# Four-chunk norms, fetched expert weights and a re-staged state-space layer in a four-layer transformer kernel

### What is the reference?

```python
def _layernorm(x, axis=-1, eps=1e-05):
    m = jnp.mean(x, axis=axis, keepdims=True)
    v = jnp.var(x, axis=axis, keepdims=True)
    return (x - m) / jnp.sqrt(v + eps)
...
def _rmsnorm(x, w):
    rms = jax.lax.rsqrt(jnp.mean(x * x, axis=-1, keepdims=True) + EPS)
    return w * x * rms
```

### Which lines change?

Norms: the variances of four chunks are made side by side, each by a matmul of 32 columns into its own 32 partitions of one PSUM tile; one logarithm and one exponential serve four chunks; a matmul with a row of ones then spreads each chunk's row over 128 partitions in PSUM, from which VectorE scales; of the shifts ScalarE takes three in four. The root-mean-square norms scale in the same VectorE instruction. Experts: the weights of layers 1 and 2 are fetched by the routing stage (`Fetched`), and the rows of routing weights are written to DRAM and read back by DMA, broadcast over the partitions, into a ring of four tiles. State-space layer: the input stage runs all convolutions first and the softplus in groups of four chunks; the first decays are made at its end; the scan loads its tokens four windows of eight steps at a time; the diagonal blocks are made on GpSimd; the output stage keeps three chunks loaded and adds one chunk late. Routing computes its two halves one after the other.

```diff
@@ -146,102 +146,125 @@
...
-            def variance(c, par):
...
-                pe.matmul(var_ps[par][:, :], ones_over_d[:, :], sq[par][:, :], start=True, stop=True).then_inc(var_done, 1)
...
+            def variances(h):
+                pe.wait_ge(squared, SIDE * (h + 1))
+                for j in range(SIDE):
+                    mm = pe.matmul(var_ps[h][32 * j:32 * j + 32, :], ones_over_d[:, 0:32], sq[j][:, :], start=True, stop=True)
+                mm.then_inc(var_done, 1)
...
+                for j in range(SIDE):
+                    r = slice(32 * j, 32 * j + 32)
+                    pe.matmul(wide_ps[j][:, :], head[r, :], rstd[h][r, :], start=True, stop=True).then_inc(spread, 1)
...
+                    mean(c)
+                if c == SIDE:
+                    variances(0)
+            variances(1)
+            for h in range(HALVES):
+                widen(h)
...
+            def shift(c):
+                act.wait_ge(scaled, c + 1)
+                for n in range(PER * c, PER * c + PER):
+                    if not by_dve(n):
+                        act.activation(batch(dst, n), batch(dst, n), ACT.Identity, scale=scale_of(n),
+                                       bias=shift_of(n)).then_inc(act_shifted, 1)
...
-            for k in range(PIECES):
-                piece = rstd[:, k * TOK // PIECES:(k + 1) * TOK // PIECES]
-                act.activation(piece, piece, ACT.Exp, scale=-0.5).then_inc(inverted, 1)
+            for c in range(NCH):
+                square(c)
+            for h in range(HALVES):
+                act.wait_ge(var_done, h + 1)
+                act.activation(rstd[h][:, :], var_ps[h][:, :], ACT.Ln, bias=eps_col[:, 0:1]).then_inc(logged, 1)
+            for h in range(HALVES):
+                act.wait_ge(logged, h + 1)
+                act.activation(rstd[h][:, :], rstd[h][:, :], ACT.Exp, scale=-0.5).then_inc(inverted, 1)
...
-            def shift(k):
-                dve.wait_ge(scaled, k + 1)
-                for n in range(k * NBATCH // PIECES, (k + 1) * NBATCH // PIECES):
-                    piece = dst[:, n * SEQ:(n + 1) * SEQ]
-                    if centred:
-                        dve.tensor_scalar(piece, piece, scale_of(n), shift_of(n), ALU.mult, ALU.add).then_inc(shifted, 1)
...
+            for c in range(NCH):
+                dve.wait_ge(spread, c + 1)
+                if centred:
+                    dve.tensor_tensor(chunk(dst, c), chunk(dst, c), wide_ps[c % SIDE][:, :], ALU.mult).then_inc(scaled, 1)
...
+                    if by_dve(n):
+                        dve.wait_ge(scaled, c + 1)
+                        dve.tensor_scalar(batch(dst, n), batch(dst, n), scale_of(n), shift_of(n), ALU.mult,
+                                          ALU.add).then_inc(dve_shifted, 1)
...
+                    dve.scalar_tensor_tensor(out=chunk(dst, c), in0=chunk(src, c), scalar=scale_of(PER * c),
+                                             in1=wide_ps[c % SIDE][:, :], op0=ALU.mult, op1=ALU.mult).then_inc(scaled, 1)
...
@@ -1393,13 +1434,26 @@
...
                 if c + 1 < NCH:
                     gates(c + 1)
-            by_token(NCH - 1)
+                steps(c)
+            for c in range(FOUR):
+                exponential(c)
+            for c in range(FOUR):
+                log(c)
+            for c in range(FOUR):
+                exponential(FOUR + c)
+                by_token(c)
+            for c in range(FOUR, NCH):
+                log(c)
+            for c in range(FOUR, NCH):
+                by_token(c)
+            act.activation(a_exp[:, :, :], a_log[:, :, :], ACT.Exp).then_inc(sem("a_done"), 1)
+            act.wait_ge(sem("a_ready"), 1)
+            act.wait_ge(sem("summed"), 2 * NCH)
+            step_decays(act, decay[0], dt, a_neg, 0, range(HF * NS)).then_inc(sem("expd"), 1)
+            act.wait_ge(sem("expd"), 1)
...
@@ -1479,55 +1544,66 @@
...
+            def rows(j):
+
+                if j >= 2:
+                    sp.wait_ge(sem("fed"), 4 * SOME * (j - 1))
+                of = tok_rows[:, :].rearrange("(b v h p) f -> h p b v f", b=NBATCH, h=2, p=4)
+                for p in range(4):
+                    for h in range(2):
+                        sp.dma_start(tok[j % 2][32 * p + 16 * h:32 * p + 16 * h + 16, :, :],
+                                     of[h, p][:, SOME * j:SOME * (j + 1), :]).then_inc(tok_in[j % 2], 16)
+
+            rows(0)
...
-            by_time = tok_rows.rearrange("(b v h p) f -> p h b v f", v=NWIN, h=2, p=4)
-            for p in range(4):
...
@@ -1614,25 +1679,30 @@
...
+            def b_diagonal(v):
...
+                of = tok[v // SOME % 2][:, v % SOME, D:WIDE].unsqueeze(1).unsqueeze(3).to_broadcast([P, 2 * GR, NS, B8])
+                pool.tensor_tensor(b_blk[v % 2][:, :, :, :], diag_b[:, :, :, :], of, ALU.mult).then_inc(sem("b_ready"), 1)
...
+            pool.wait_ge(sem("b_loaded"), 16)
+            b_diagonal(0)
+            pool.wait_ge(sem("c_loaded"), 16 * (1 + GR))
+            c_of = c_in[:, :, :].rearrange("p g t -> p (g t)").unsqueeze(2).to_broadcast([P, GR * SEQ, B8])
+            pool.tensor_tensor(c_blk[:, :, :], c_of, diag_c[:, :].unsqueeze(1).to_broadcast([P, GR * SEQ, B8]),
+                               ALU.mult).then_inc(sem("c_ready"), 1)
+            for v in range(1, NWIN):
+                b_diagonal(v)
...
-                dve.tensor_tensor(b_blk[v % 2][:, :, :, :], diag_b[:, :, :, :], of, ALU.mult).then_inc(sem("b_ready"), 1)
...
-            dve.tensor_tensor(c_blk[:, :, :], c_of, diag_c[:, :].unsqueeze(1).to_broadcast([P, GR * SEQ, B8]),
-                              ALU.mult).then_inc(sem("c_ready"), 1)
...
@@ -1661,70 +1729,72 @@
...
-        HF = 2
+        HF, AHEAD = 2, 3
...
+
+            def gate(c):
...
+                dve.wait_ge(sum_done, 2 * c + 2)
...
+            def add(c):
                 dve.wait_ge(out_done, c + 1)
...
+            for c in range(NCH):
+                gate(c)
+                if c >= 1:
+                    add(c - 1)
+            add(NCH - 1)
...
@@ -1793,6 +1863,8 @@
...
+            if fetch is not None:
+                fetch.start(sp)
...
@@ -2715,9 +2793,26 @@
...
-            for dst, s in loads:
-                sp.dma_start(dst, s).then_inc(sem("w_loaded"), 16)
-            sp.wait_ge(sem("w_loaded"), 16 * len(loads))
+            if picks:
+                sp.dma_start(spread[:, :], wT[0:experts, :]).then_inc(sem("stored"), 16)
...
+                sp.wait_ge(sem("stored"), 16)
+                for c in range(NCH):
+                    for k in range(picks):
+                        n = picks * c + k
+                        if n >= WRING:
+                            before = n - WRING
+                            sp.wait_ge(sem("weighed"), NB * (before // picks) + last_of[before % picks] + 1)
+                        for j in range(OF):
+                            rows = slice(j * P // OF, (j + 1) * P // OF)
+                            sp.dma_start(weight[k % WRING][rows, :],
+                                         spread[OF * k + j:OF * k + j + 1, c * CH:(c + 1) * CH].to_broadcast([P // OF, CH])
+                                         ).then_inc(spread_in[k % WRING], 16)
...
-                        reuse(pe, sem("weight_copied"), c, blocks[i], 1, picks)
-                        pe.matmul(wb_ps[:, :], pick[:, blocks[i], :], w_parts[:, bass.ds(c * CH, CH)],
-                                  start=True, stop=True).then_inc(sem("spread"), 1)
...
-                        act.activation(weight[k % 2][:, :], wb_ps[:, :], ACT.Copy).then_inc(sem("weight_copied"), 1)
```

More of the change, by code:

```diff
@@ L160, in norm_stage, with batch @@
         block = ctx.enter_context(nc.Block())
         def chunk(a, c):
[L163 to L173, removed]
+            return a[:, c * CH:(c + 1) * CH]
+        def batch(a, n):
+            return a[:, n * SEQ:(n + 1) * SEQ]
@@ L175, in _, with by_dve @@
+        def by_dve(n):
+            return n % 4 == 3
         @block.tensor
         def _(pe):
-            def variance(c, par):
-                pe.wait_ge(squared, after(c, 1, 1))
-                if later(c, 2):
-                    pe.wait_ge(logged, after(c, 1, -1))
-                pe.matmul(var_ps[par][:, :], ones_over_d[:, :], sq[par][:, :], start=True, stop=True).then_inc(var_done, 1)
-            def step(c, par):
-                if centred:
[L185 to L189, removed]
@@ L190, in _, with mean @@
-            chunks(pe, step)
-            variance(NCH - 1, 1)
+            def mean(c):
+                if c >= 2:
+                    pe.wait_ge(centred_done, c - 1)
+                pe.matmul(mean_ps[c % 2][:, :], ones_over_d[:, :], chunk(src, c), start=True, stop=True).then_inc(mean_done, 1)
+            def variances(h):
[3 more added lines that the diff above has]
+                mm.then_inc(var_done, 1)
@@ L193, in _ @@
+            variances(1)
+            for h in range(HALVES):
+                widen(h)
+        @block.gpsimd
```

(160 more changed lines are left out.)

443 lines of the change are left out of this document (181 added, 262 removed).

### What did one profiled run look like?

The page is one execution under the profiler, slowest core; times in us unless marked ns, Lnnn a source line. Parts: engine busy times, 40 slices in busy tenths (PEclk is TensorE's granted clock), DMA queues, the critical chain, the costliest instruction groups (busy, mean ns, idle before and its releaser), DMA issues. The chain is left out here.

```text
span 4344.2 us, 85004 instructions
## 1 busy us (share of the span) xinstructions
PE 3361.2 (77%) x32673; PEld 1889.1 (43%) x32673; DVE 2182.9 (50%) x4698; ACT 1684.9 (39%) x3292; POOL 792.8 (18%) x800
## 2 busy tenths in 40 slices
PE   4999368768996699949999977987288885499844
PEld 2555245424553344425555533433155552255433
DVE  2665552234444333336555633235299995356452
ACT  2444112122333344414343444547477771334400
POOL 1110017611100244322211202320000000111003
PEclk7999679977987899969999988997599997799957
DMA  2221034202220100022222201002500002122013
GB/s 74 64 57 35 7 109 98 38 29 67 58 56 2 49 0 0 0 46 44 46 47 42 37 1 37 0 5 84 82 1 1 2 1 79 50 64 57 23 48 106
DMA packets 226358, 178.77 MB, mean 41 GB/s; under 512 B 94994, under 2 KB 201244, under 8 KB 221564
## 3 DMA queue, kind: packets, MB, share of 16 engines
q1 hardware_dynamic: 212884, 163.40, 15.0%
q0 software_dynamic: 13120, 10.27, 1.6%
HBM read 111.28 MB, written 59.15 MB: 39 GB/s over the span
## 5 line engine op out<-in xcount | busy, mean ns | idle before, releaser
L601 ACT ACTIVATE att_prob<-att_slot 128x768 f32<-128x768 f32 (+1 forms) x384 | 283.9, 740 | 458.2 <-PE att_slot L494 316.2
L707 DVE TENSOR_REDUCE att_neg<-att_slot 128x6 f32<-128x768 f32 (+1 forms) x384 | 329.7, 862 | 238.6 <-PE att_slot L469 147.0
L1179 DVE TENSOR_REDUCE att_neg<-att_slot 128x6 f32<-128x768 f32 x256 | 244.8, 956 | 226.0 <-PE att_slot L975 222.3
L1100 ACT ACTIVATE att_prob<-att_slot 128x768 f32<-128x768 f32 x256 | 207.6, 811 | 329.2 <-PE att_slot L989 329.1
L2749 PE MATMUL e_g_ps<-main_hT,e_gate_w 128*128 (+1 forms) x528 | 271.3, 597 | 0.0
L2761 PE MATMUL e_out_ps<-e_hid,e_down_w 128*128 128x512 f32 x528 | 266.3, 594 | 0.0
L2785 ACT ACTIVATE e_weight<-e_wb_ps 128x512 f32<-128x512 f32 x192 | 114.6, 597 | 255.5 <-PE e_wb_ps L2746 235.1
L2804 POOL TENSOR_TENSOR e_hid<-e_mid,e_weight 128x512 f32<-128x512 f32 x128 | 162.3, 1268 | 282.0 <-PE e_out_ps L2761 136.6
L2833 DVE TENSOR_TENSOR e_mid<-e_act,e_u_ps 128x512 f32<-128x512 f32 x128 | 87.4, 687 | 225.4 <-PE e_u_ps L2752 209.3
L1642 DVE SCALAR_TENSOR_TENSOR ssm_kept<-ssm_decay_ps,ssm_states 128x256 f32<-128x256 f32 x512 | 189.3, 406 | 8.2 <-PE ssm_decay_ps L1529 7.7
L1648 DVE TENSOR_TENSOR ssm_moved<-ssm_kept,ssm_feed_ps 128x256 f32<-128x256 f32 x512 | 187.5, 403 | 1.4 <-PE ssm_feed_ps L1517 1.2
(11 more groups left out here) (480 smaller groups left out, 7158.8 us busy)
## 6 DMA issues: line engine op xcount, KB each, us to landing
stack_rows<-att_parts SPq DMA_DIRECT2D x192, 96.0 KB, 2.3
att_qst<-stack_rows SPq DMA_DIRECT2D x96, 96.0 KB
att_kst<-stack_rows SPq DMA_DIRECT2D x96, 96.0 KB
att_qst<-stack_rows SPq DMA_DIRECT2D x96, 64.0 KB
att_kst<-stack_rows SPq DMA_DIRECT2D x96, 64.0 KB
e_gate_w<-in_m_gate_w SPq DMA_DIRECT2D x6, 1024.0 KB, 4.9
e_down_w<-in_m_down_w SPq DMA_DIRECT2D x6, 1024.0 KB, 9.2
diff_q<-att_parts SPq DMA_DIRECT2D x64, 96.0 KB, 2.1
```

What stands on the lines that cost most here:

```text
L601: act.activation(prob[(k // 2) % 2][:, 2 * (k % 2):2 * (k % 2) + 2, :], x[:, :, 0:SW], ACT.Exp, scale=SCALE).then_inc(sem("exped"), 1)
L707: dve.tensor_reduce(neg[:, 2 * k:2 * k + 2, :], x, AX.X, ALU.max, negate=True).then_inc(sem("maxed"), 1)
L1100: act.activation(prob[(k // 2) % 2][:, 2 * (k % 2):2 * (k % 2) + 2, :], slot_of("t", k)[:, :, 0:SW], ACT.Exp, scale=SCALE).then_inc(sem("e ...
L1179: dve.tensor_reduce(neg[:, :, k, :], x, AX.X, ALU.max, negate=True).then_inc(sem("maxed"), 1)
```

### How long did it take before?

| what | value |
|---|---|
| median of 3 runs | 4344.78 us |
| profiled execution | 4346.16 us, span 4344.2 us |
| PE busy | 3361.2 us (77%) |
| DVE busy | 2182.9 us (50%) |
| ACT busy | 1684.9 us (39%) |
| POOL busy | 792.8 us (18%) |
| granted TensorE clock, mean | 0.874 |

### What did the forecast say?

Stages were taken to run one after another, so gains add: norms 80, experts 80, state-space layer about 110, in sum 270 us. 4345 - 270 = 4075 us, 8 in 10 between 4005 and 4150.

### Faster or slower?

New time over old: 0.9517, so faster.

The changed kernel took 4141.08 us (median of 4 runs, 4134.11 to 4144.07) against 4346.07 for the kernel before beside it: a ratio of 0.9517, with a 95% interval of 0.9505 to 0.9530, or 205 us less. The span of the profiled execution went from 4344.2 to 4132.0 us.

The account below looks back on a forecast made before the run.

Parts of the forecast that it names:

- Experts, 80 us forecast: Experts of layers 1 and 2: spreading matmuls off TensorE save 45 us, weights fetched during routing about 20 and 15.
- The way to slower: Layer 1's 128 broadcast tiles: at twice 2.7 us each, 346 us lost, near 4420 us; chance of slower 0.03.
- State-space input stage, and the wait for tokens: State-space layer: loading an eighth of the tokens first saves some 40 us, fewer table loads in the input stage 30.
- Output stage, 20 us forecast: State-space output stage: pipelining it saves 20 us.
- Diagonal blocks moved off the scan's VectorE: State-space scan: GpSimd takes 21.6 us of diagonal blocks off VectorE, counted as saved.
- Norms, 8 us each or 80 for ten forecast: Ten norms: fewer logarithms, shifts shared with ScalarE, four 32-column matmuls costing little more than one; 8 us each, 80 together.

### Why was the prediction right, and where a term was wrong?

The main cause of the 205 us: loads and handovers during which the engines stood idle, and matmuls on a TensorE that was full, were taken off the path in the state-space layer and in the experts of layers 1 and 2. With the state-space stages put back alone the kernel took 4239.80 us and these stages 101.2 us more; with routing and experts put back alone, 4225.92 us and 87.9 us more; with the norms put back alone, 4163.42 us and only 26.1 us more. The new time, 4141.08 us, lies within the 4005 to 4150 us forecast, but 66 us above the 4075 named as likeliest and 9 us inside its upper end. The norms, 53 us short, explain most of that; the diagonal blocks moved to GpSimd were 19 us short, and the output stage and the experts gave 11 us more than forecast. The runs put back whole layers; how their gain divides into the terms below is read from the two timelines.

- **Experts, 80 us forecast: right in size and mechanism.** The stages of routing and experts fell by 83.3 us. The forecast was 35 us for weights fetched during routing and 45 for the spreading matmuls taken off TensorE. The wait for the weights, from the last routing weight to the first expert instruction, fell from 20.9 to 0.5 us in layer 1 and from 18.3 to 0.5 in layer 2, together 38.3; routing itself, whose halves now run one after the other, gave 5.3, for which nothing was forecast. The experts run 29.6 and 10.2 us shorter, together 39.8. In layer 1 TensorE was full before and stays full (25.0 of 25 us), so a matmul removed is time removed: a spread's successor started 0.22 us after it, which for 128 spreads is 28 us.
- **The way to slower, broadcast tiles landing too late, did not come.** The two 128 KB transfers of a layer-1 tile take a median of 3.0 us from issue to landing and go four tiles ahead; TensorE stays full while they move at 89 GB/s.
- **State-space input stage, and the wait for tokens, 70 us forecast: right.** The forecast was 40 us for a scan that starts on an eighth of its tokens, and 30 for fewer table loads on ScalarE. The scan's first instruction comes 11.9 us after the last write to a token tile, most of it filled by the first decays, where it came 49.3 us later: 37.4 us less. The rest of the stage gave 32.6 us; its table loads fell from 25 to 6, or from 32.1 to 7.7 us of ScalarE. The 30 us had been put down without a working, so that the size came out is in part luck.
- **Output stage, 20 us forecast: 27.5.** Right in mechanism, a little low, and also put down without a working. VectorE waited 3.5 to 3.9 us for TensorE in each of eight chunks; with three chunks kept loaded and the addition one chunk late it is busy 27.0 of 30.4 us.
- **Diagonal blocks moved off the scan's VectorE, 21.6 us forecast: wrong.** The step read VectorE's spared work as time saved. The whole scan got 2.9 us shorter, though with one long block that the step did not count (4.4 us on VectorE) VectorE was spared 26.0. GpSimd's multiplications hold up VectorE's clipping of the states: over 512 instructions its mean rose from 277 to 323 ns, or 23.3 us. With the blocks put back on VectorE and all else kept, the clipping took 280 ns again and the scan 488.6 us against 487.7. The timeline shows the clipping pair at 1.06 instead of 0.48 us, ending with GpSimd's instruction, while the addition beside it, which reads PSUM, keeps its pace. The Trainium skill, page "SBUF — State Buffer", section "Who interferes with whom", has this as an exclusive lock: of a VectorE instruction in a two-port mode, which `tensor_scalar` can enter, and a GpSimd instruction, the one issued first holds the shared ports for its whole length and the other waits; a VectorE instruction with at most one SBUF input, outside those modes, does not contend. The trace agrees for GpSimd's instruction being first, with the figures above; it does not record the mode of an instruction, and the other direction was not measured.
- **Norms, 8 us each or 80 for ten forecast: the term that failed most, 26.8 measured.** The forecast counted what the change drops (six of eight logarithms, three of four shifts on VectorE) and that four 32-column matmuls cost little more than one. The matmuls and the stretch up to the last variance went the way it said: in layer 2's first norm the four variances take 1.06 us side by side, where one 128-column matmul took 1.02 or 1.13, and the part up to the last variance fell from 16.6 to 11.8 us, by 41.3 us over ten norms. The forecast took the end of the four exponentials as its mark, but only the first of them stood ahead of VectorE: they run from 1854.05 to 1857.95 us, and the scaling starts at 1855.21. What it left out is the matmul that spreads the rows again, a new hop between exponential and scaling. It takes 2.09 us, most of what the wait from last variance to first scaling grew by, from 3.2 to 5.6 us; and as its four PSUM banks are used twice, VectorE stops for 1.77 us halfway. With the second half spread into four banks that were free by then, the norms took 20.2 us less and the kernel 4116.69 us. So of the 53 us missing, 20 are shown to be the reused banks. Of the rest, the longer wait before the first scaling, 1.7 to 2.4 us a norm, adds up to 22.6 by the two timelines, which no run took away; some 10 remain, by which the estimate of 8 us itself was too high.

### What carries over to other kernels?

Price the hop that a packed computation needs to get its result back, and not only the work that it drops: a spread of 2 us stood on the path in each of ten norms and was taken twice through the same PSUM banks. Before a piece of work is moved from VectorE to GpSimd, ask which VectorE instructions it will overlap: here 26.0 us of moved work came back as 23.3 us of longer clipping. Where a profile shows a stretch in which no engine works but a DMA queue does, ask whether the next stage can start on a first part of the load, and what work can fill what is left: here 49.3 us became 11.9, most of it filled with the first decays.

### What did the runs show that was not expected?

TensorE's granted clock inside a norm. The four variances and the four spreads are 8 records each over 512 columns, and the spreads took twice as long. In the stretches of the changed kernel (length, busy us of PE, PEld, DVE, ACT and POOL with their instructions, granted clock, DMA share, GB/s):

```profile
1786.00:1787.10 1.10, 1.04 (x8) 0.16 (x8) 0.00 (x0) 1.08 (x2) 0.00 (x0) 1.00 0.00 0
1790.60:1792.70 2.10, 2.07 (x8) 0.49 (x8) 0.00 (x0) 0.45 (x1) 0.00 (x0) 0.50 0.00 0
1795.80:1797.90 2.10, 2.06 (x8) 0.55 (x8) 0.34 (x1) 0.91 (x2) 0.00 (x0) 0.50 0.00 0
```

The variances ran at the granted clock of 1.00, the level of 2.4 GHz; TensorE then stood idle for 3.46 us behind logarithm, table load and exponential, and for 3.17 us between the two spreads, and both spreads ran at 0.50, the level of 1.2 GHz, at twice the time for as many records. If the time goes with the clock, the packing by rows is as complete as that by columns: 2.07 us at half the clock would be 1.04 at the full one, which no run shows for a whole spread. The Trainium skill, page "TensorE: Matmul & The Clock Gate", section "Part 3: Packing small matmuls — row/col tiling", says that tiles of 32 rows or 32 columns run concurrently in the array; the column kind agrees, 8 records in 1.04 us at the full clock, where the two records of one 128-column matmul took 1.02 or 1.13.
